# Chosen mirrored rows: one VectorE multiply-add per 128x128 tile in place of a GpSimd multiplication and a VectorE addition

## The chip, the cores and the metric

One core of one Trainium2 chip runs the whole program in one launch. The metric is the device time of that core in microseconds (us), lower is better. In the profile the engines are PE (TensorE), PEld (its weight loads), DVE (VectorE), ACT (ScalarE), POOL (GpSimd) and SP (SyncE, which here only issues transfers); DVEq, POOLq and the like are their sequencers.

## The reference, cut to what matters

Four residual layers run on 16 sequences of 512 rows of 128 features: a gated attention stand-in, a mixture of experts, an ordinary attention with 16 heads, and the same mixture of experts again. Each layer takes the layer norm of the running `x`.

```python
def _L0_attn_a_ref(x, router_w, router_b, wq, wk, wv):
    rw = jnp.einsum('bld,d->bl', x, router_w[0]) + router_b[0]
    topk_value, topk_index = jax.lax.top_k(rw, ROUTER_K)          # ROUTER_K = 128 of l = 512
    ...
    output = jnp.zeros((b, l, d), x.dtype)
    output = output.at[barange, topk_index].set(s_output)
    output = output.at[barange, topk_index].set(x[barange, l - 1 - topk_index])
    return output

x = x + _L0_attn_a_ref(_layernorm(x), ...)
x = x + _L0_ffn_ref(_layernorm(x), ...)      # each row goes to one of 8 experts
x = x + _L0_attn_b_ref(_layernorm(x), ...)
x = x + _L0_ffn_ref(_layernorm(x), ...)
```

The second `set` overwrites the first, so the first layer comes down to this: in every sequence the 128 rows with the highest router score get, added to them, the normalised row that lies mirrored in the sequence (row 511 - i for row i); all other rows stay as they are.

## The kernel before

The program runs five parts one behind the other, with a barrier of all engines between them: `setup`, `route`, `experts(0)`, `attention`, `experts(1)`. The change touches `route` alone, and what `setup` leaves for it.

`setup` holds all 8192 rows on the chip as 64 tiles of 128 rows (`tiles`, four tiles to a sequence): ACT writes the normalised rows into the first 128 columns of each tile, the input rows stay in the second 128. TensorE turns each sequence upside down with an anti-diagonal matrix, and ACT copies the result from PSUM into `mirrored` (128 partitions x 64 tiles x 128). VectorE finds the 128 highest scores per sequence and leaves `chosen` (128 partitions x 4 x 16, 1.0 for a chosen row, else 0.0), indexed by tile within the sequence and by sequence.

`route` works in 8 chunks of 8 tiles (two sequences). Its order on each engine is written out by hand:

- GpSimd multiplies the mirrored rows of a chunk by `chosen` in place, one instruction per chunk (L607 to L611), all 8 chunks ahead of everything else. It then fills the padding rows (`fill_pads`, a memset at L412 and an iota at L413), and then issues 64 indirect transfers (L619), one per tile, which scatter the finished rows to their expert's region in DRAM. Ahead of the 8 transfers of a chunk it waits for that chunk's row numbers `row_i` (L135) and its sums (L562).
- VectorE does, per chunk, `statistics` (wait for `masked`, L543 adds the masked mirrored rows to the input rows, L547 takes the statistics of the 8 tiles), 15 small steps `norms` (L90 to L110, the last writes `r_bias`), `sums` (L562) and 9 small steps `place` (L121 to L135, the last writes `row_i`). Chunks 0 and 1 have their statistics and norms first; then `chunk(r)` does the statistics of chunk r + 2, the sums of chunk r, and interleaves the norms of chunk r + 2 with the places of chunk r. `chunk(0)` is written out, chunks 1 to 5 run in a loop with the tile number in a register, and the last two chunks have only sums and places.
- ACT normalises a chunk once `r_bias` is there (L508), for the experts and for the routing scores, TensorE turns it and multiplies it with the experts' centroids, and ranks rows within their expert.
- SP sends the padding rows out as soon as they are filled.

`route` ends when the last of the 64 scatters has landed; `experts(0)` then loads its first block (L667).

Of the kernel before, what the change touches and what calls it, by code (L numbers as in the profile page):

```python
# [20 lines left out]
ALU = mybir.AluOpType  # L21
# [3 lines left out]
P = 128  # L25
B, L, D = 16, 512, 128
T = B * L
NT = T // P
TPB = L // P
# [22 lines left out]
def hold(e, sem, value, passed):  # L52

    need(e, sem, value)
    e.sem_inc(passed, 1)  # L55
# [60 lines left out]
def place_step_of(dve, i, tiles, logits, first_e, most, best, hit, rank, p_rank, p_total, taken, row_f, row_i):  # L116


    shape = (P, tiles, E)
    if i in (0, 3):  # L120
        return dve.tensor_reduce(most, logits if i == 0 else best, AX.X, ALU.max)  # L121
    if i == 1:
        return dve.tensor_tensor(best, logits, most.unsqueeze(2).broadcast_to(shape), ALU.is_equal)
    if i == 2:
        return dve.tensor_tensor(best, best, first_e.unsqueeze(1).broadcast_to(shape), ALU.mult)
    if i == 4:
        return dve.tensor_tensor(hit, best, most.unsqueeze(2).broadcast_to(shape), ALU.is_equal)
    if i == 5:
        return dve.tensor_tensor(rank, p_rank, taken.unsqueeze(1).broadcast_to(shape), ALU.add)
    if i == 6:  # L130
        dve.tensor_tensor(taken, taken, p_total, ALU.add)
        return dve.tensor_tensor(rank, rank, hit, ALU.mult)
    if i == 7:
        return dve.tensor_reduce(row_f, rank, AX.X, ALU.add)
    return dve.tensor_copy(row_i, row_f)  # L135
# [12 lines left out]
def build(nc, x, router_w, router_b, w_qkv, w_out, cent, ln_g, ln_b, w1, b1, w2, b2, rope, out):  # L148
    ctx = ExitStack()

    def sem(name):
        return ctx.enter_context(nc.semaphore(name))
# [13 lines left out]
    with ctx:  # L166
# [243 lines left out]
        def fill_pads(pool, pads, ready):  # L410

            pool.memset(pads[:, :, 0:2 * D], 0.0).then_inc(ready, 1)  # L412
            pool.iota(pads[:, :, 2 * D].bitcast(I32), [[P, pads.shape[1]]], base=T, channel_multiplier=1).then_inc(ready, 1)  # L413
# [8 lines left out]
        def route(rows, tiles, taken):  # L422
# [8 lines left out]
            CH = 8  # L431
            CHUNKS = NT // CH
            with ExitStack() as own:
# [19 lines left out]
                def s(name):  # L453
                    return sem(f"{name}0")

                masked, x1_ready, norm_done, place_step = s("masked"), s("x1_ready"), s("norm_done"), s("place_step")
                h_ready, xn_ready, sum_done = s("h_ready"), s("r_xn"), s("r_sum")
                ht_done, ht_ready, logit_done = s("ht_done"), s("ht_ready"), s("logit_done")
                rank_done = s("rank_done")
# [3 lines left out]
                with nc.Block() as block:  # L463

                    @block.sync
                    def _(sp):

                        sp.wait_ge(pad_ready, 3)
                        for each in sorted_rows:
                            dump = each[E * REGION:SORTED_ROWS, :].rearrange("(k p) d -> p k d", p=P)  # L470
                            sp.dma_start(dump, pads[:, E:E + DUMP, :]).then_inc(pads_out, 16)
                        send_pads(sp, 0, rows, pads, pads_known, pads_out)
                        sp.wait_ge(pads_out, 16 * (2 + E))
                        sp.sem_inc(passed, 1)
# [59 lines left out]
                    @block.vector  # L534
                    def _(dve):
                        dve.tensor_copy(taken[:], region_e[:]).then_inc(dv, 1)
                        dve.wait_ge(dv, 1)

                        def statistics(r):
                            eight = bass.ds(CH * r, CH)  # L540

                            dve.wait_ge(masked, r + 1)
                            dve.tensor_tensor(tiles[:, eight, D:2 * D], tiles[:, eight, D:2 * D],  # L543
                                              mirrored[:, eight, :], ALU.add).then_inc(x1_ready, 1)
                            hold(dve, x1_ready, r + 1, passed)
                            for k in range(CH):
                                last = dve.bn_stats(st[:, k, :], tiles[:, bass.ds(CH * r + k, 1), D:2 * D])  # L547
                            last.then_inc(norm_done, 1)

                        def norms(r, i):  # L550

                            eight = bass.ds(CH * r, CH)
                            dve.wait_ge(norm_done, (NORM_STEPS + 1) * r + i + 1)
                            norm_step(dve, i, st[:], mean[:], t[:], v[:], w[:], t2[:], u2[:], scale[:, :, eight],
                                      bias[:, :, eight]).then_inc(norm_done, 1)

                        def sums(r):

                            for k in range(2):
                                four = tiles[:, bass.ds(CH * r + TPB * k, TPB), D:2 * D]  # L560
                                dve.wait_ge(xn_ready, 2 * r + k + 1)
                                dve.tensor_tensor(four, four, h_f[k][:], ALU.add).then_inc(sum_done, 1)  # L562

                        def place(r, i):

                            if i == 0:
                                dve.wait_ge(logit_done, 2 * r + 2)
                            else:
                                dve.wait_ge(place_step, PLACE * r + i)
                            if i == 5:  # L570
                                dve.wait_ge(rank_done, r + 1)
                            place_step_of(dve, i, CH, p_logit[:], first_e[:], most[:], best[:], hit[:], rank[:], p_rank[:],
                                          p_total[:], taken[:], row_f[:], row_i[:, bass.ds(CH * r, CH)])\
                                .then_inc(place_step, 1)

                        def chunk(r):


                            statistics(r + 2)
                            sums(r)  # L580
                            for i in range(NORM_STEPS):
                                norms(r + 2, i)
                                if i < 5:
                                    place(r, i)
                                elif 8 <= i < 12:
                                    place(r, i - 3)

                        for r in range(2):
                            statistics(r)
                            for i in range(NORM_STEPS):  # L590
                                norms(r, i)
                        chunk(0)
                        with dve.Fori(1, CHUNKS - 2) as r:
                            chunk(r)
                        for r in range(CHUNKS - 2, CHUNKS):
                            sums(r)
                            for i in range(PLACE):
                                place(r, i)
                        dve.wait_ge(place_step, PLACE * CHUNKS)
                        make_tables(dve, Order(dve, dv, 1), tables, taken, pads_known)  # L600

                    @block.gpsimd
                    def _(pool):
                        pool.iota(tiles[:, :, 2 * D].bitcast(I32), [[P, NT]], base=0, channel_multiplier=1)\
                            .then_inc(pad_ready, 1)

                        with pool.Fori(0, B // 2) as r:  # L607
                            two = mirrored[:, bass.ds(CH * r, CH), :].rearrange("p (b j) d -> p b j d", j=TPB)
                            picked = chosen[:, :, bass.ds(2 * r, 2)].rearrange("p j b -> p b j").unsqueeze(3)
                            pool.tensor_tensor(two, two, picked.broadcast_to((P, 2, TPB, D)), ALU.mult)\  # L610
                                .then_inc(masked, 1)  # L611
                        fill_pads(pool, pads, pad_ready)
                        hold(pool, pad_ready, 3, passed)

                        for i in range(NT):
                            if i % CH == 0:
                                hold(pool, place_step, PLACE * (i // CH + 1), passed)
                                hold(pool, sum_done, 2 * (i // CH + 1), passed)
                            pool.indirect_dma_start(rows, bass.IndirectOffsetOnAxis(row_i[:, i:i + 1], 0),  # L619
                                                    tiles[:, i, :], None).then_inc(sent, 16)  # L620
                        pool.wait_ge(sent, 16 * NT)
                        pool.sem_inc(passed, 1)
# [875 lines left out]
        with ExitStack() as first:  # L1498
            tiles = sb("tiles", [P, NT, ROW], to=first)
            mirrored = sb("mirrored", [P, NT, D], to=first)  # L1500
            chosen = sb("chosen", [P, TPB, B], to=first)
# [34 lines left out]
```

## Time and profile before

| | us |
|---|---|
| median of 3 runs | 1564.96 |
| lowest and highest run | 1564.83, 1572.15 |
| profiled execution | 1568.97 |
| its span, first to last instruction | 1567.2 |
| busy: PE, PEld, DVE, ACT, POOL | 1246.7, 666.0, 1215.1, 1023.4, 637.4 |
| `route`, from its first instruction on POOL to the first load of `experts(0)` | 85.82 to 219.00 |

A row of a timeline gives the start of an instruction (or of several of one kind merged, "x8") in us from the start of the span, its duration in us, its engine, its line and what it reads and writes, and in brackets the idle time ahead of it with what ended it. A row that groups a line gives the count, the busy time in us and the mean duration in ns. Spans on POOL are rough. The engines' busy shares over the whole program say little on `route`, which is less than a tenth of it, so the rows come from its own stretch.

### The profile page before, as it was taken

What the parts mean: (1) busy time and instruction counts of PE and PEld (TensorE: products, weight loads), DVE (VectorE), ACT (ScalarE), POOL (GpSimd) and SP (SyncE); (2) the same over time, 40 slices, a digit from 0 to 9 for tenths busy, and PEclk for the clock granted to TensorE, in tenths of its full rate; (3) what the DMA queues carried; (4) which work ended last, traced back from release to release, by engine and by line L of the source; (5) the groups of instructions that cost most, each with busy time, mean ns of one, the idle gap of its engine ahead of it and who ended that gap; (6) DMA issues with size and microseconds to landing.
All of it is one profiled execution on the core that took longest, in us unless ns stands there. A gap on an engine that the chain in (4) does not pass through costs nothing. (4 is left out here: it accounts for less than half of the span.)

```text
span 1567.2 us, 37399 instructions
## 1 busy us (share of the span) xinstructions
PE 1246.7 (80%) x9119; PEld 666.0 (42%) x9120; DVE 1215.1 (78%) x3674; ACT 1023.4 (65%) x2323; POOL 637.4 (41%) x637
## 2 busy tenths in 40 slices
PE   0416439993589999999989989989999998828997
PEld 0415439993223333333323323333333332218997
DVE  7788526665699999999989989999999997145664
ACT  4418415551217888888878878878888887724654
POOL 2256735556134413524614614614633611043554
PEclk9955559996559999999999999999999999958998
DMA  7012323331000000000000000000000000023332
GB/s 229 0 54 73 126 80 97 103 103 47 13 1 15 16 2 16 29 16 16 29 17 17 29 17 16 29 18 15 29 23 2 22 23 16 8 68 92 103 102 68
DMA packets 59963, 69.67 MB, mean 44 GB/s; under 512 B 8939, under 2 KB 49188, under 8 KB 59812
## 3 DMA queue, kind: packets, MB, share of 16 engines
q1 hardware_dynamic: 47808, 40.50, 9.2%
q0 software_dynamic: 10752, 26.30, 5.0%
q8 instruction: 67, 1.10, 0.3%
q10 hardware_dynamic: 1252, 1.08, 0.3%
q14 instruction: 84, 0.69, 0.2%
HBM read 36.57 MB, written 30.49 MB: 43 GB/s over the span
## 5 line engine op out<-in xcount | busy, mean ns | idle before, releaser
L1097 DVE TENSOR_REDUCE neg<-p_max 128x1 f32<-128x512 f32 x1024 | 674.4, 678 | 74.2 <-PE p_max L1384 70.7
L1271 ACT ACTIVATE prob<-p_s 128x512 f32<-128x512 f32 x1024 | 582.1, 606 | 164.1 <-PE p_s L1345 154.7
L1384 PE MATMUL p_max<-k_t,q_t 64*128 64x512 bf16 x1024 | 344.6, 400 | 51.9 <-DVE neg L1097 38.7
L1345 PE MATMUL p_s<-q_t,k_t 64*128 64x512 bf16 x1024 | 356.2, 389 | 11.7 <-ACT prob L1271 10.7
L763 ACT ACTIVATE hid<-p_hid,pack 128x128 f32<-128x128 f32 x576 | 164.3, 368 | 187.9 <-PE p_hid L723 187.8
L1359 PE MATMUL p_o<-prob,val 128*32 128x512 f32 x2048 | 275.4, 609 | 9.5 <-ACT o_t L1277 6.4
L1384 PEld LDWEIGHTS p_max<-k_t,q_t 64*128 64x128 bf16 x1024 | 75.4, 94 | 352.9 <-DVE neg L1097 291.0
L1009 POOL COPY val<-qkv 128x512 f32<-128x512 f32 x16 | 10.1, 631 | 397.7 <-PE p_o L1359 384.8
L678 DVE COPY w_blk<-w_sb 128x512 f32 x144 | 61.6, 428 | 130.1 <-PE p_hid L723 85.8
L732 PE MATMUL p_res<-w_sb,hid 128*128 x1152 | 155.0, 278 | 2.9 <-issue 1.9
L723 PE MATMUL p_hid<-xn_t,w_blk 128*128 128x128 f32 x1152 | 155.6, 279 | 0.0
L723 PEld LDWEIGHTS p_hid<-xn_t,w_blk 128*128 128x128 f32 x1152 | 143.4, 196 | 0.5 <-issue 0.4
L732 PEld LDWEIGHTS p_res<-w_sb,hid 128*128 128x128 f32 x1152 | 140.5, 192 | 6.6 <-issue 5.4
L1345 PEld LDWEIGHTS p_s<-q_t,k_t 64*128 64x128 bf16 x1024 | 84.3, 93 | 90.7 <-ACT prob L1271 86.1
L772 POOL DMA_INDIRECT x<-res,x_ids x72 | 72.6, 1008 | 84.6 <-DVE res L690 77.9
L772 POOL DMA_INDIRECT out_dram<-res,x_ids x72 | 70.9, 985 | 87.4 <-DVE res L690 80.5
L1024 POOL DMA_INDIRECT sorted<-image,x_row x64 | 62.6, 978 | 95.6 <-DVE x_row L135 81.0
L1266 ACT ACTIVATE q_t<-p_b 128x512 bf16<-128x512 bf16 x128 | 78.8, 616 | 30.3 <-PE p_b L1371 30.3
L716 PE MATMUL p_xn<-ident,x_blk 128*128 128x128 f32 x144 | 40.6, 282 | 60.9 <-DMA x_blk<-sorted 60.9
L619 POOL DMA_INDIRECT sorted<-tiles,row_i x64 | 69.0, 1078 | 36.3 <-issue 34.4
L1359 PEld LDWEIGHTS p_o<-prob,val 128*32 128x32 f32 x2048 | 41.4, 108 | 82.1 <-issue 67.5
L1414 PE MATMUL p_b<-wt,hn_t 128*128 128x384 f32 x128 | 67.0, 609 | 4.6 <-ACT qkv L1227 2.9
(235 smaller groups left out, 1915.7 us busy)
## 6 DMA issues: line engine op xcount, KB each, us to landing
x_blk<-sorted SPq DMA_DIRECT2D x144, 128.5 KB, 2.0
xb<-x SPq DMA_DIRECT2D x16, 256.0 KB, 3.4
xr<-x SPq DMA_DIRECT2D x16, 256.0 KB, 3.1
q_t<-neg_t SPq DMA_DIRECT2D x192, 4.0 KB
sorted<-pads SPq DMA_DIRECT2D x2, 1028.0 KB, 7.0
w_sb<-in_L_ffn_W_dram SPq DMA_DIRECT2D x1, 2048.0 KB, 10.2
x<-res,x_ids POOLq DMA_INDIRECT x72, 2.3
out_dram<-res,x_ids POOLq DMA_INDIRECT x72, 2.3
```

Source lines behind the costliest of these rows:

```text
L619: pool.indirect_dma_start(rows, bass.IndirectOffsetOnAxis(row_i[:, i:i + 1], 0), tiles[:, i, :], None).then_inc(sent, 16)
L723: last = pe.matmul(p_hid[k % 2][:, c, :], w1_blk[:, k % 2, c * P:(c + 1) * P], xn_t[:, k % 2, :], start=True, stop=True)
L732: last = pe.matmul(p_res[k % 2][:, 0:D], hid[:, k % 2, c, :], w2_sb[:, bass.ds(e * FC + c, 1), :], start=(c == 0), stop=(c == FC - 1))
L763: last = act.activation(hid[:, k % 2, c, :], p_hid[k % 2][:, c, :], ACT.Relu, bias=b1_t[:, bass.ds(e * FC + c, 1)])
L772: pool.indirect_dma_start(dst, bass.IndirectOffsetOnAxis(ids[:, k % RING:k % RING + 1], 0), res[:, k % RING, :], None).then_inc(out_sent[k ...
L1097: dve.tensor_reduce(neg[:, j, 2 * g + a:2 * g + a + 1], max_bank(n)[:], AX.X, ALU.max, negate=True)\
L1266: act.activation(q_t[par][:, g, :], p_bb[:, 0:L], ACT.Copy).then_inc(query_ready, 1)
L1271: act.activation(prob[s % 2][:, k, :], p_s[k % 2][:], ACT.Exp, scale=SCALE)\
L1345: pe.matmul(p_s[k % 2][:], k_t[par][rows, h // 2, t * P:(t + 1) * P], q_t[par][rows, h // 2, :], start=True, stop=True).then_inc(s_done, 1)
L1359: last = pe.matmul(p_o[VW * j:VW * (j + 1), :], val[par][:, at:at + VW], prob[s % 2][:, j, :], start=(t == 0), stop=(t == TPB - 1))
L1384: pe.matmul(max_bank(n)[:], q_t[par][slot(a), g, j * P:(j + 1) * P], k_t[par][slot(a), g, :], start=True, stop=True).then_inc(max_done, 1)
L1414: pe.matmul(p_b[:, 0:3 * D], hn_t[:, j * P:(j + 1) * P], wt[:, 0:3 * D], start=True, stop=True).then_inc(qkv_done, 1)
```

## The change

In `route` alone the chosen mirrored rows are added by VectorE in one instruction per tile, which multiplies the tile's mirrored rows by that tile's column of `chosen` (one number per partition, read from memory) and adds the input rows. GpSimd's 8 multiplications, their loop and the semaphore `masked` are gone. Where a chunk had one VectorE addition over 8 tiles, it now has 8 multiply-adds over one tile each; only the last signals `x1_ready`.

```diff
-                masked, x1_ready, norm_done, place_step = s("masked"), s("x1_ready"), s("norm_done"), s("place_step")
+                x1_ready, norm_done, place_step = s("x1_ready"), s("norm_done"), s("place_step")
...
                         def statistics(r):
-                            eight = bass.ds(CH * r, CH)
-
-                            dve.wait_ge(masked, r + 1)
-                            dve.tensor_tensor(tiles[:, eight, D:2 * D], tiles[:, eight, D:2 * D],
-                                              mirrored[:, eight, :], ALU.add).then_inc(x1_ready, 1)
+                            for n in range(CH):
+                                one = bass.ds(CH * r + n, 1)
+                                last = dve.scalar_tensor_tensor(tiles[:, one, D:2 * D], mirrored[:, one, :],
+                                                                chosen[:, n % TPB, bass.ds(2 * r + n // TPB, 1)],
+                                                                tiles[:, one, D:2 * D], ALU.mult, ALU.add)
+                            last.then_inc(x1_ready, 1)
                             hold(dve, x1_ready, r + 1, passed)
...
-                        with pool.Fori(0, B // 2) as r:
-                            two = mirrored[:, bass.ds(CH * r, CH), :].rearrange("p (b j) d -> p b j d", j=TPB)
-                            picked = chosen[:, :, bass.ds(2 * r, 2)].rearrange("p j b -> p b j").unsqueeze(3)
-                            pool.tensor_tensor(two, two, picked.broadcast_to((P, 2, TPB, D)), ALU.mult)\
-                                .then_inc(masked, 1)
                         fill_pads(pool, pads, pad_ready)
```

On GpSimd, at the start of `route`, the program order is this (lines of before with a minus, of after with a plus; an unmarked line is in both):

```order
-L602 UNCONDITIONAL_BRANCH
-L604 IOTA tiles 128x64
-L607 UNCONDITIONAL_BRANCH
-L607 ISA
-L610 ISA
-L610 TENSOR_TENSOR mirrored<-mirrored,chosen 128x1024
-L607 REGISTER_ALU
-L607 COMPARE_AND_BRANCH
+L603 UNCONDITIONAL_BRANCH
+L605 IOTA tiles 128x64
 L412 MEMSET pads 128x16x256
 L413 IOTA pads 128x16
```

The loop of multiplications is out, and the memset of the padding rows stands right behind the first iota.

On VectorE, in the loop over chunks 1 to 5, the same stretch from the loop's head to the first statistics, before:

```order
L593 UNCONDITIONAL_BRANCH
L593 ISA
L543 ISA [waits masked0]
L543 ISA
L543 TENSOR_TENSOR tiles<-tiles,mirrored 128x8x128
L547 BN_STATS st<-tiles 128x6 [waits x1_ready0]
L547 ISA
L547 BN_STATS st<-tiles 128x6
```

and after (of the 8 multiply-adds the last two are shown):

```order
L542 ISA x2
L542 SCALAR_TENSOR_TENSOR tiles<-mirrored,chosen,tiles 128x128
L542 ISA x2
L542 SCALAR_TENSOR_TENSOR tiles<-mirrored,chosen,tiles 128x128
L49 REGISTER_ALU
L548 BN_STATS st<-tiles 128x6 [waits x1_ready0]
L548 BN_STATS st<-tiles 128x6 x7
```

In the loop each multiply-add has two register instructions of VectorE's sequencer ahead of it; those between the statistics are gone, and so is the wait for GpSimd.

## Rows read from the trace of the kernel before

**Rows 1.** Stretches: length; busy PE, PEld, DVE, ACT, POOL; granted clock; DMA share; GB/s.

```profile
80.00:120.00 40.00, 6.21 (x31) 5.61 (x32) 35.06 (x95) 9.20 (x24) 19.80 (x11) 0.51 0.17 53
160.00:200.00 40.00, 15.67 (x109) 14.34 (x108) 17.66 (x77) 15.15 (x38) 30.55 (x32) 0.50 0.38 125
```

**Rows 2.** Timeline around the end of `route`, all engines.

```profile
209.98 0.97 POOL L619 DMA_INDIRECT sorted<-tiles,row_i  x1 [0.31 <-issue]
219.00 6.48 SPq L667 DMA_DIRECT2D x_blk<-sorted  x6
```

**Rows 3.** The scatters as a group, and single ones from POOL's timeline.

```profile
L619 POOL DMA_INDIRECT sorted<-tiles,row_i x64 | 69.0, 1078 | 36.3 <-issue 34.4 <-DVE row_i L135 1.5 <-DVE tiles L562 0.3
122.74 1.98 POOL L619 DMA_INDIRECT sorted<-tiles,row_i  x1 [17.05 <-issue]
131.99 1.81 POOL L619 DMA_INDIRECT sorted<-tiles,row_i  x1 [0.30 <-issue]
134.11 0.97 POOL L619 DMA_INDIRECT sorted<-tiles,row_i  x1 [0.30 <-issue]
135.38 1.50 POOL L619 DMA_INDIRECT sorted<-tiles,row_i  x1 [0.30 <-issue]
```

**Rows 4.** POOL's timeline at the start of `route`.

```profile
85.82 0.25 POOL L604 IOTA tiles<- 128x64 int32 x1 [29.88 <-POOLq L222]
86.13 15.99 POOL L610 TENSOR_TENSOR mirrored<-mirrored,chosen  x8
102.07 3.50 POOL L412 MEMSET pads<- 128x4096 f32 x1
```

**Rows 5.** VectorE's timeline, chunk 0.

```profile
85.85 0.24 DVE L536 COPY taken<-region_e 128x8 f32<-128x8 f32 x1 [0.45 <-PEq L222]
88.15 2.84 DVE L543 TENSOR_TENSOR tiles<-tiles,mirrored 128x1024 f32<-128x1024 f32 x1 [2.06 <-POOL mirrored L610]
91.14 1.65 DVE L547 BATCH_NORM_STATS2 st<-tiles 128x6 f32<-128x128 f32 x8 [0.15 <-DVE tiles L543]
92.83 1.83 DVE L90 TENSOR_TENSOR r_mean<-st 128x8 f32<-128x8 f32 x1
94.58 0.16 DVE L91 TENSOR_TENSOR r_t<-st 128x8 f32<-128x8 f32 x1
94.66 1.88 DVE L92 TENSOR_TENSOR r_v<-st 128x8 f32<-128x8 f32 x1
100.31 5.29 DVE L100 TENSOR_SCALAR r_w<-r_v 128x8 f32<-128x8 f32 x1
```

**Rows 6.** VectorE's timeline, chunk 1, the start of chunk 2, and two later rows.

```profile
107.83 1.22 DVE L543 TENSOR_TENSOR tiles<-tiles,mirrored 128x1024 f32<-128x1024 f32 x1
110.87 0.17 DVE L90 TENSOR_TENSOR r_mean<-st 128x8 f32<-128x8 f32 x1
114.18 1.22 DVE L543 TENSOR_TENSOR tiles<-tiles,mirrored 128x1024 f32<-128x1024 f32 x1
121.50 0.17 DVE L135 CAST row_i<-row_f 128x8 int32<-128x8 f32 x1
131.73 1.23 DVE L543 TENSOR_TENSOR tiles<-tiles,mirrored  x1 [0.64 <-issue]
140.66 1.22 DVE L543 TENSOR_TENSOR tiles<-tiles,mirrored  x1 [0.60 <-issue]
```

**Rows 7.** VectorE's timeline in `experts(0)`: operations on a 128x128 tile.

```profile
302.70 0.41 DVE L680 TENSOR_SCALAR xn_t<-p_xn,pack 128x128 f32<-128x128 f32 x1
303.02 0.28 DVE L683 TENSOR_TENSOR x_blk<-x_blk,b_sb 128x128 f32<-128x128 f32 x1
```

**Rows 8.** Start of `attention`: one memset of POOL, and VectorE beside memsets.

```profile
379.22 3.53 POOL L950 MEMSET stack<- 128x4096 bf16 x1
382.61 0.16 DVE L1066 TENSOR_TENSOR t_b<-st_b 128x4 f32<-128x4 f32 x1
375.81 3.50 DVE L1048 COPY taken<-region_e 128x8 f32<-128x8 f32 x1 [9.48 <-PEq L658]
```

## The prediction, made before the changed kernel was run

> **What bounds the kernel now.** I read the stretches first, since only `route` changes. The chain of waits that the page prints covers only the end of the program, so it says nothing here. In the late part of `route` POOL is busy for 30.55 of 40 us and VectorE for 17.66; in the early part it is the other way round, 35.06 for VectorE and 19.80 for POOL [rows 1]. So `route` has two limits in turn. From 122.74 to the end POOL sends 64 scatters, each 0.3 us behind the last, and the next stage loads its first block 8 us after the last of them [rows 2, 3]; every us by which the first scatter starts earlier, or by which the 64 get shorter, moves all that follows. Before 122.74 the limit is VectorE's chain to the first row numbers: statistics and norms of chunks 0 and 1, statistics of chunk 2, then `row_i` at 121.50 [rows 6].
>
> Next, the two timelines of that early part, side by side. POOL's eight multiplications fill 86.13 to 102.12, and the memset of the padding rows 102.07 to 105.57 [rows 4]. In the same time VectorE's chunk 0 crawls: the first addition waits 2.06 us for a product and then takes 2.84 us where the next takes 1.22; steps of 8 numbers take 1.83, 1.88 and 5.29 us where such a step takes 0.17 in chunk 1; only the statistics keep their pace [rows 5, 6]. A short step ends whenever one of POOL's multiplications ends. So POOL's work doesn't merely feed VectorE, it holds it. From the end of `taken` (86.09) to the start of chunk 1's addition (107.83) chunk 0 takes 21.7 us; chunk 1, from its addition to chunk 2's, takes 114.18 - 107.83 = 6.35 us [rows 5, 6].
>
> **The change, part by part.**
>
> Removed: POOL's 15.99 us of multiplication. None of it is on the scatters' path by itself, all of it is on VectorE's, by the holding. POOL has nothing else to do before the first scatter but the memset, so it is idle in the freed time. SP's transfer of the padding rows moves forward with the memset; the DMA engines have nothing else then, and I cost it at nothing.
>
> Added: 64 multiply-adds on 128x128 tiles in place of 8 additions of 1.22 us. No row shows this form. From below, an addition of two such tiles in SBUF without a number per partition takes 0.28 us; from above, a scaling with two such numbers, its input in PSUM, takes 0.41 us [rows 7]. The multiply-add has one such number, so I take the middle, 0.34. The next operation starts 0.08 us before the end of the last (302.70 + 0.41 against 303.02) [rows 7], so eight last 7 x 0.26 + 0.34 = 2.16 us; by the ends 7 x 0.20 + 0.28 = 1.68 and 7 x 0.33 + 0.41 = 2.72. Against 1.22 that is 0.94 us more per chunk (0.46 to 1.50). In the loop each has two register instructions ahead of it; the statistics lose theirs, and I count that as even.
>
> Chunk 0 in the new order: the multiply-adds start behind `taken`, at 86.15, and end at 88.31. The statistics follow after 0.15 and take 1.65 [rows 5], to 90.11; the norms of chunk 1 take 114.18 - 110.87 = 3.31 from their first step to the next chunk's start [rows 6], so chunk 1 starts at 93.45 with 0.03 between. It was 107.83: 14.4 us earlier. Chunks 1 and 2 then cost 0.94 us more each ahead of `row_i`, so the first scatter comes 12.5 us earlier, at 110.2.
>
> The memset now stands directly behind POOL's first iota, at about 86.1, beside these multiply-adds. The rows of a like place: while a memset of the same size ran from 379.22, an addition of two SBUF tensors on VectorE took 0.16 us, but a copy beside the memset ahead of it took 3.50 [rows 8]. A multiply-add has two SBUF inputs, like the addition, so I let it pass; by 90.1, when the first scaling step of the norms comes, the memset is over (86.1 + 3.5 = 89.6). The Trainium skill, "SBUF — State Buffer", section "Who interferes with whom", states it as a rule: an instruction of VectorE with two SBUF inputs contends with a GpSimd instruction that reads SBUF and not with one that only writes it. The trace agrees, with the 0.16 us beside the memset and the 1.83 us beside a multiplication; were every GpSimd instruction in the way, the sum would be 9.0 instead of 12.5, the second rival below.
>
> The scatters themselves: 64 took 69.0 us, and undisturbed one takes 0.97, so 69.0 - 62.1 = 6.9 us are lost. A scatter that starts while VectorE runs one of its long additions lasts until that addition ends and about 0.85 us more: the one that started at 131.99, while L543 ran from 131.73 to 132.96, took 1.81; the first, at 122.74, took 1.98 and the one at 135.38, beside L562, 1.50. The scatter at 134.11, with no long addition running at its start, took 0.97 [rows 3, 6]. Five chunks meet L543 in the loop, at about 0.8 us each, 4.0 in all. With eight short operations in its place the loss may go to almost nothing (the scatter gets in between two of them), which gives back at most 3 to 4 us; or the whole row of them shuts it out. In that case a scatter falls into it 0 to 1.27 us after its start (the interval of the scatters), so it loses 2.16 - 0.64 = 1.5 us on average, 7.6 in all, 3.6 more than now. I take no change, between the two.
>
> What is late next: nothing. VectorE's loop takes 140.66 - 131.73 = 8.93 us per chunk [rows 6] and would take 9.9; POOL needs at least 8 x 1.27 = 10.2 per chunk, so it stays behind VectorE and covers the 0.94 us of chunks 3 to 7. That cover is thin: it is gone when the eight take more than 1.22 + 1.27 = 2.5 us, and each us beyond costs up to five.
>
> The sum is 12.5 us off the profiled execution: span 1567.2 to 1554.7, execution 1568.97 to 1556.5. That execution lies 4.0 us above the median of 1564.96, and nothing in the change acts on that distance, so I carry the 12.5 over to the median: 1552.5.
>
> **The rivals.** A measurement of this kernel can tell about 0.5%, 7.8 us, from no change.
>
> 1. The scatters slip in between the multiply-adds. For it: during POOL's multiplications one of them got its turn between two short VectorE steps that stood directly behind each other, L91 and L92 at 94.58 and 94.66 [rows 5]. Against it: a 128-wide operation holds its inputs longer than an 8-wide one. It would give back 3 us more: 1549.5.
>
> 2. The memset catches the start. `taken` is a copy, the kind that a memset did hold for 3.50 us [rows 8], and it stands beside the iota with the memset now directly behind it; L100, waiting at the end of the last multiplication, lost to the memset and took 5.29 us [rows 4, 5]. Against it: the copy at 375.81 got its turn between two memsets that followed each other without a gap [rows 8]. It costs 3.5 us: 1556.0.
>
> 3. The multiply-adds shut the scatters out, 3.6 us, or 6 us with the upper price of 2.72: 1556 to 1560 with the later start that goes with it.
>
> 4. Slower than before. The multiply-adds in the loop, with their register instructions and their number from memory, cost more than any row shows, and shut the scatters out too. With b for the length of eight, the first scatter moves by 3b - 19.0 and the five meetings by 5 x (b - 0.64) - 4.0; the sum is 8b - 26.2, nothing at b = 3.28, or 0.41 us per operation. At 0.45 each (b = 3.6) the kernel is 2.6 us slower: 1567.5. Against it: the dearest row steps by 0.33.
>
> 5. The gain is made and given back. The stages behind `route` start at the lower of the clock's two levels (0.50, 1.2 GHz, in the rows of `route`) [rows 1]; should the rise come at another place in their work, some us of matrix work run at half the speed, which could take back half of it: about 1558.
>
> **How the numbers follow.** The forecast as worked out has a chance of 0.45, rival 1 0.20, rival 2 0.14, rival 3 0.13, rival 5 0.05, rival 4 0.03. The forecast and rival 1 lie more than 7.8 us below the median, rival 2 too but narrowly, rival 3 half: faster 0.79, same 0.18, slower 0.03. The range: the low end is rival 1 with the low price of the multiply-add (1.5 us less) and a little scatter, 1547; the high end takes in rivals 2 and 3 and part of the 7 us by which one of the three runs lies above the others: 1561.
>
> **What would show it.** Right, if in the profile after the first multiply-add starts near 86.1, chunk 0's short norm steps all take about 0.17, chunk 1 starts near 93.5, the first scatter is at about 110 and the last near 197.5, and the load of `experts(0)` at about 206.5. The price is right if a multiply-add takes 0.28 to 0.41 and eight 1.7 to 2.7. Rival 2 shows as `taken` or a first multiply-add of about 3.5 us, rivals 1 and 3 in how many scatters take over 1.2 us and how long. If VectorE still holds at long steps with POOL idle, the reading of the first 20 us is wrong, and so is the prediction.

## The result, and the profile after

The changed kernel takes 1554.06 us (median of 5 runs, 1551.43 to 1554.62) against 1564.96, 10.9 us less. The ratio worked out from all the runs is 0.9918 with a 95% interval of 0.9898 to 0.9939; that of the two medians alone, 0.9930, lies in it. The forecast was 1552.5. Its profiled execution took 1554.23 us, span 1552.4.

VectorE's timeline of the changed kernel at the start of `route`; the columns are those of the rows before (start, duration, engine, line, operation). These rows answer to [rows 5, 6].

```profile
85.80 3.66 DVE L536 COPY taken<-region_e 128x8 f32<-128x8 f32 x1 [0.44 <-PEq L222]
89.50 2.19 DVE L542 SCALAR_TENSOR_TENSOR tiles<-mirrored,chosen,tiles 128x128 f32<-128x128 f32 x8
91.84 1.65 DVE L548 BATCH_NORM_STATS2 st<-tiles 128x6 f32<-128x128 f32 x8
93.52 0.17 DVE L90 TENSOR_TENSOR r_mean<-st 128x8 f32<-128x8 f32 x1
...
94.36 0.17 DVE L100 TENSOR_SCALAR r_w<-r_v 128x8 f32<-128x8 f32 x1
...
96.83 2.18 DVE L542 SCALAR_TENSOR_TENSOR tiles<-mirrored,chosen,tiles 128x128 f32<-128x128 f32 x8
...
112.43 0.17 DVE L135 CAST row_i<-row_f 128x8 int32<-128x8 f32 x1
...
113.42 2.37 DVE L542 SCALAR_TENSOR_TENSOR tiles<-mirrored,chosen,tiles  x8 [0.32 <-issue]
...
123.32 2.39 DVE L542 SCALAR_TENSOR_TENSOR tiles<-mirrored,chosen,tiles  x8 [0.51 <-issue]
```

The long steps of chunk 0 are gone: L90 takes 0.17 where it took 1.83, L100 0.17 where it took 5.29 [rows 5]. Eight multiply-adds take 2.19 us (2.16 was worked out). New is the first row: the copy `taken` takes 3.66 us where it took 0.24. POOL's timeline shows beside what:

```profile
85.78 0.25 POOL L605 IOTA tiles<- 128x64 int32 x1 [29.87 <-POOLq L222]
85.91 3.54 POOL L412 MEMSET pads<- 128x4096 f32 x1
...
113.66 1.17 POOL L615 DMA_INDIRECT sorted<-tiles,row_i  x1 [24.12 <-issue]
115.14 0.97 POOL L615 DMA_INDIRECT sorted<-tiles,row_i  x1 [0.30 <-issue]
...
117.69 1.96 POOL L615 DMA_INDIRECT sorted<-tiles,row_i  x1 [0.31 <-issue]
...
123.77 1.05 POOL L615 DMA_INDIRECT sorted<-tiles,row_i  x1 [0.30 <-issue]
...
127.67 1.89 POOL L615 DMA_INDIRECT sorted<-tiles,row_i  x1 [0.30 <-issue]
...
199.23 0.97 POOL L615 DMA_INDIRECT sorted<-tiles,row_i  x1 [0.30 <-issue]
```

The memset now starts before the iota has ended, and the copy ends with it, at 89.46. The first scatter comes 9.1 us earlier (113.66 against 122.74), the last 10.8 us earlier (199.23 against 209.98) [rows 2, 3]. So 9.1 us were won ahead of the scatters and 1.7 within them. The scatters that start beside the multiply-adds (113.66, 123.77) take 1.17 and 1.05, where they took 1.98 and 1.81; those beside the sums (117.69, 127.67) now take 1.96 and 1.89, where the one of [rows 3] took 1.50.

The load of `experts(0)` shows that `route` handed on all of it, 208.06 against 219.00 [rows 2], 10.9 us:

```profile
208.06 13.77 SPq L663 DMA_DIRECT2D x_blk<-sorted  x9
```

The two profiled spans lie further apart than that, 14.8 us. The other 3.9 lie in stages that the change doesn't touch; from the start of `attention` to the first load of `experts(1)` the profiles of this study take between 1031 and 1039 us. A few us are therefore read in `route` itself, below: as the time from POOL's iota at the start of `route` to the first scatter (36.9 us before, 27.9 after), and from the start of the first scatter to that of the last (87.2 and 85.6).

### The profile page after: what moved, and what is told of

It is laid out like the page before. It is cut to its first block and busy times, and to the rows that moved or that the text cites. A ratio compares the mean times of both kernels' runs of the same rounds, so it can differ in the third digit from the quotient of the medians.

```text
span 1552.4 us, 37453 instructions
## 1 busy us (share of the span) xinstructions
PE 1244.5 (80%) x9119; PEld 666.6 (43%) x9120; DVE 1214.2 (78%) x3730; ACT 1023.3 (66%) x2323; POOL 618.3 (40%) x629
## 5 line engine op out<-in xcount | busy, mean ns | idle before, releaser
L615 POOL DMA_INDIRECT sorted<-tiles,row_i x64 | 67.3, 1052 | 43.3 <-issue 41.5
```

## The experiments

Each run was timed beside the kernel before on its own chip, so ratios are compared and not times. The runs with idle memsets and with the constant factor ran once each, and only their traces are read.

**Idle products.** Is it the holding that was removed, or only the wait for the products? GpSimd's multiplications are put back where they stood, but nobody reads their result.

```diff
+                        with pool.Fori(0, B // 2) as r:
+                            two = mirrored[:, bass.ds(CH * r, CH), :].rearrange("p (b j) d -> p b j d", j=TPB)
+                            picked = chosen[:, :, bass.ds(2 * r, 2)].rearrange("p j b -> p b j").unsqueeze(3)
+                            pool.tensor_tensor(spare[:, bass.ds(CH * r, CH), :].rearrange("p (b j) d -> p b j d", j=TPB), two,
+                                               picked.broadcast_to((P, 2, TPB, D)), ALU.mult).then_inc(spared, 1)
                         fill_pads(pool, pads, pad_ready)
```

> The changed kernel with GpSimd's eight multiplications put back ahead of the memset, into a spare buffer that nobody reads and nobody waits for. Theory (holding): VectorE's chunk 0 is held as before, its short steps or its multiply-adds take up to 1.9 us each until the multiplications end near 102, the first scatter comes at 121 to 125 and the time is 1561 to 1567, about as before. Rival (what was won is the wait for the products, since no engine depends on them any more): first scatter near 113.7, time near 1554.

Timelines of VectorE and POOL in this run:

```profile
86.31 15.50 DVE L544 SCALAR_TENSOR_TENSOR tiles<-mirrored,chosen,tiles 128x128 f32<-128x128 f32 x8
104.00 1.13 DVE L94 TENSOR_SCALAR r_mean<-r_mean 128x8 f32<-128x8 f32 x1
...
86.33 15.32 POOL L613 TENSOR_TENSOR spare<-mirrored,chosen  x8
101.60 3.51 POOL L412 MEMSET pads<- 128x4096 f32 x1
124.69 1.17 POOL L622 DMA_INDIRECT sorted<-tiles,row_i  x1 [19.47 <-issue]
```

The ratio is 0.9996 (0.9977 to 1.0014): all of the gain is gone, with no engine waiting for the products. VectorE's eight multiply-adds take 15.50 us beside eight multiplications, one to each. The theory stands, and the wait as the cause falls.

**Idle memsets.** The same with GpSimd busy for as long, but writing only: eight memsets of 128x2048 in place of the multiplications.

```diff
+                        for r in range(8):
+                            if r:
+                                pool.wait_ge(spared, r)
+                            pool.memset(spare[:], 0.0).then_inc(spared, 1)
                         fill_pads(pool, pads, pad_ready)
```

> The changed kernel with eight memsets of 128x2048 into a spare buffer, about 1.8 us each, ahead of the memset of the padding rows: GpSimd is as busy as with the multiplications, but reads nothing. Theory (write-only work holds VectorE's copies and scalings, not what has two SBUF inputs): the multiply-adds of chunk 0 take 2.2 us, its additions 0.17; of its norm steps only the scalings L94, L100, L101 and L103 and what waits behind them are held, up to 2 us each and 3.5 beside the last memset; first scatter at 114 to 121. Rival (any GpSimd work holds everything): multiply-adds take 10 us or more, as beside the idle products (15.5), first scatter at 123 or later.

VectorE's and POOL's timelines:

```profile
85.78 1.96 DVE L538 COPY taken<-region_e 128x8 f32<-128x8 f32 x1 [0.44 <-PEq L222]
87.78 2.19 DVE L544 SCALAR_TENSOR_TENSOR tiles<-mirrored,chosen,tiles 128x128 f32<-128x128 f32 x8
93.57 1.62 DVE L100 TENSOR_SCALAR r_w<-r_v 128x8 f32<-128x8 f32 x1
...
85.89 14.86 POOL L613 MEMSET spare<- 128x2048 f32 x8
116.46 1.17 POOL L621 DMA_INDIRECT sorted<-tiles,row_i  x1 [12.14 <-issue]
```

The multiply-adds keep their 2.19 us; the copy (1.96 us) and scalings such as L100 (1.62) are held, and the first scatter comes 30.7 us after the iota, 2.8 later than in the changed kernel. The Trainium skill, "SBUF — State Buffer", section "Who interferes with whom", says that an instruction of VectorE with two SBUF inputs contends only with GpSimd work that reads SBUF, while copies and scalings can take the shared pair of ports. The trace agrees: 15.50 us beside reading work, 2.19 beside writing work of about the same length (15.32 and 14.86 us).

**Memset behind `taken`.** The changed kernel, with one wait on GpSimd.

```diff
+                        pool.wait_ge(dv, 1)
                         fill_pads(pool, pads, pad_ready)
```

> The changed kernel, but GpSimd waits for the copy `taken` before it fills the padding rows. Theory: the memset held the copy (3.66 us in the changed kernel, 85.80 to 89.46) and nothing else; with the wait the copy takes about 0.2, the multiply-adds start near 86.1 although the memset now runs beside them (two SBUF inputs against a write only), the first scatter comes 3.4 us earlier, near 110.2, and the time is about 1550.5. Rival: a memset holds the multiply-adds too; then they start or end near 89.7, the first scatter stays near 113.7 and the time near 1554.

Timelines:

```profile
86.27 2.19 DVE L542 SCALAR_TENSOR_TENSOR tiles<-mirrored,chosen,tiles 128x128 f32<-128x128 f32 x8
...
86.29 3.51 POOL L412 MEMSET pads<- 128x4096 f32 x1
110.44 1.17 POOL L616 DMA_INDIRECT sorted<-tiles,row_i  x1 [20.53 <-issue]
```

The multiply-adds run beside the memset at full speed, and the first scatter comes 24.5 us after the iota, 3.4 earlier than in the changed kernel. The memset held the copy and nothing else. The time cannot show 3.4 us: the ratio is 0.9908 (0.9875 to 0.9941) against 0.9918.

**Plain addition.** What do the eight instructions cost, and what do they give the scatters? The old addition over 8 tiles takes their place.

```diff
-                            for n in range(CH):
...
-                            last.then_inc(x1_ready, 1)
+                            eight = bass.ds(CH * r, CH)
+                            dve.tensor_tensor(tiles[:, eight, D:2 * D], tiles[:, eight, D:2 * D],
+                                              mirrored[:, eight, :], ALU.add).then_inc(x1_ready, 1)
```

> The changed kernel with VectorE's old addition over 8 tiles in place of the eight multiply-adds; the multiplication by `chosen` is left out altogether, so every mirrored row is added. Theory: an addition of 1.22 in place of 2.18 us in chunks 0 to 2 brings the first scatter 2.9 us forward, to about 110.8; but the scatters meet five long additions in the loop again, at 0.7 to 1.0 us each in place of 0.1, so first to last scatter takes 87 to 89 us in place of 85.6 and the time is about 1552.5 to 1554. Rival (the length of the scatters has nothing to do with the form of the addition): first to last 85.6, time 1551.

Timelines:

```profile
110.56 1.23 DVE L541 TENSOR_TENSOR tiles<-tiles,mirrored  x1 [0.19 <-issue]
...
110.93 1.90 POOL L612 DMA_INDIRECT sorted<-tiles,row_i  x1 [21.22 <-issue]
114.41 1.55 POOL L612 DMA_INDIRECT sorted<-tiles,row_i  x1 [0.30 <-issue]
```

The first scatter comes 25.0 us after the iota, 2.9 earlier than in the changed kernel: 3 x 0.96, the price of the multiply-adds in chunks 0 to 2. First to last scatter is 87.1 us, 1.5 more than in the changed kernel: the form of this step does act on the scatters. The ratio is 0.9930 (0.9902 to 0.9958).

**Split sums.** If short instructions let a scatter in, the sums should be split as well.

```diff
-                                four = tiles[:, bass.ds(CH * r + TPB * k, TPB), D:2 * D]
                                 dve.wait_ge(xn_ready, 2 * r + k + 1)
-                                dve.tensor_tensor(four, four, h_f[k][:], ALU.add).then_inc(sum_done, 1)
+                                for j in range(TPB):
+                                    one = tiles[:, bass.ds(CH * r + TPB * k + j, 1), D:2 * D]
+                                    last = dve.tensor_tensor(one, one, h_f[k][:, j:j + 1, :], ALU.add)
+                                last.then_inc(sum_done, 1)
```

> The changed kernel with each of the two sums of a chunk done as four additions over one tile in place of one over four. Theory (a scatter that starts beside VectorE's two-input work waits for the instruction that runs, not for the row of them): the scatters of 1.9 us beside the sums go down to 1.0 to 1.2, first to last scatter takes 80.5 to 82 us in place of 85.6; the first scatter comes 0.4 us later; time about 1550. Rival (eight additions in a row shut a scatter out as two do): first to last 85.6 or more, time 1554.5 or more.

```profile
118.08 1.69 DVE L564 TENSOR_TENSOR tiles<-tiles,h_f 128x128 f32 x8
...
118.28 2.36 POOL L617 DMA_INDIRECT sorted<-tiles,row_i  x1 [0.31 <-issue]
...
139.37 2.56 POOL L617 DMA_INDIRECT sorted<-tiles,row_i  x1 [0.30 <-issue]
```

It is the other way round. The scatter ends 0.87 us after the whole row of eight (119.77), and first to last is 87.3 us. That short instructions let a scatter in by being short is refuted; the ratio is 0.9935 (0.9917 to 0.9954).

**Four runs on what lets a scatter in.** The eight sums start 0.20 us apart, the multiply-adds 0.26 to 0.29. The first of the four puts each small sum behind one of the statistics, which have one input:

```diff
                             for k in range(CH):
                                 last = dve.bn_stats(st[:, k, :], tiles[:, bass.ds(CH * r + k, 1), D:2 * D])
+                                if sums_of is not None:
+                                    if k % TPB == 0:
+                                        dve.wait_ge(xn_ready, 2 * sums_of + k // TPB + 1)
+                                    one = tiles[:, bass.ds(CH * sums_of + k, 1), D:2 * D]
+                                    total = dve.tensor_tensor(one, one, h_f[k // TPB][:, k % TPB:k % TPB + 1, :], ALU.add)
+                                    if k % TPB == TPB - 1:
+                                        total.then_inc(sum_done, 1)
```

> The changed kernel with the two sums of a chunk done as eight additions over one tile (as in the run with split sums), but each placed behind one of the eight statistics, which have one input each. Theory (a scatter gets in where VectorE leaves a gap of 0.1 to 0.2 us between two instructions with two inputs in SBUF, whatever their number): the scatters beside the sums take 1.0 to 1.3 us instead of 1.9, first to last scatter 81 to 82.5 us instead of 85.6; the first scatter comes 0.4 us later (16 x 0.2 us against 1.65 + 1.27); time 3 to 4 us below the changed kernel's. Rival (only an operand read as one number per partition lets a scatter in): the scatters wait for the end of the row, 2 us and more, first to last 85 to 89 us, time as the changed kernel's or above.

Of its 64 scatters none took over 1.36 us; the busy time of the group falls from 67.3 to 64.6, and first to last to 83.7, 1.8 less than in the changed kernel. About 1 us is lost to waits for row numbers, because VectorE's loop (10.6 us per chunk in the two rows below) now takes longer than eight scatters (10.2). Its rows of two following chunks, and a scatter that waits for row numbers:

```profile
124.63 2.35 DVE L542 SCALAR_TENSOR_TENSOR tiles<-mirrored,chosen,tiles  x8 [0.65 <-issue]
135.18 2.36 DVE L542 SCALAR_TENSOR_TENSOR tiles<-mirrored,chosen,tiles  x8 [0.59 <-issue]
...
156.54 0.97 POOL L621 DMA_INDIRECT sorted<-tiles,row_i  x1 [0.89 <-DVE row_i L135]
```

The ratio is 0.9925 (0.9893 to 0.9957). The other three ask what sets the multiply-adds apart from the split sums. First a constant as the factor:

```diff
-                                                                chosen[:, n % TPB, bass.ds(2 * r + n // TPB, 1)],
+                                                                1.0,
```

> The changed kernel with the constant 1.0 in place of the column of `chosen` as the factor of the multiply-adds: the same instruction without a number per partition from memory, with the masking left out. Theory (the pointer costs about 0.06 us per instruction, and that is the gap in which a scatter gets in): eight take about 1.7 us instead of 2.18, the first scatter comes about 1.4 us earlier, and the scatters that start beside them in the loop take 1.7 to 2.4 us, as beside the split sums, instead of 1.0 to 1.2. Rival (the multiply-add as such lets a scatter in): they stay at 1.0 to 1.2.

Eight take 1.71 us in chunk 0 and 2.05 in the loop. So the number read per partition costs (2.19 - 1.71) / 8 = 0.06 us each, as estimated. The scatters beside them stay at 1.06 to 1.22 us, so the pointer doesn't let them in. The same with VectorE's loop written out, which takes the starts to 0.20 us apart:

```diff
-                        with dve.Fori(1, CHUNKS - 2) as r:
+                        for r in range(1, CHUNKS - 2):
                             chunk(r)
```

> The run with the constant factor (masking left out), with VectorE's loop written out, so that no register instruction stands between the multiply-adds and each starts 0.20 us after the last, as in the split sums; in the loop it was 0.25. Theory (it is the distance of the starts that lets a scatter in, not the form of the instruction): scatters beside the multiply-adds take 1.4 to 2.4 us. Rival (a multiply-add lets a scatter in, an addition doesn't): they stay at 1.05 to 1.25.

```profile
120.37 1.70 DVE L542 SCALAR_TENSOR_TENSOR tiles<-mirrored,tiles 128x128 f32<-128x128 f32 x8
...
121.31 1.00 POOL L615 DMA_INDIRECT sorted<-tiles,row_i  x1 [0.30 <-issue]
```

The scatter starts in the middle of the eight and takes 1.00; three others beside such rows take 0.99 to 1.28. The slowest, 1.31, started 0.46 us before its row's end, too late to tell. So it isn't the distance of the starts either. Last, the split sums written as multiply-adds by 1.0:

```diff
-                                    last = dve.tensor_tensor(one, one, h_f[k][:, j:j + 1, :], ALU.add)
+                                    last = dve.scalar_tensor_tensor(one, one, 1.0, h_f[k][:, j:j + 1, :], ALU.mult, ALU.add)
```

> The run with split sums (eight additions in a row, which shut a scatter out for 2.4 us), with each addition written as a multiply-add with the constant 1.0: the same operands, the same length, the same 0.20 us between starts, the same result. Theory (the form of the instruction decides: a multiply-add lets a scatter in between two, an addition doesn't): scatters beside the sums 1.0 to 1.3 us, first to last scatter 82 to 84 us instead of 87.3. Rival (it lies in the operands or in the place of the sums): 2.3 us and more, 87.3.

```profile
117.99 1.69 DVE L564 SCALAR_TENSOR_TENSOR tiles<-tiles,h_f 128x128 f32 x8
...
118.18 2.36 POOL L617 DMA_INDIRECT sorted<-tiles,row_i  x1 [0.31 <-issue]
```

Nothing changes against the additions: 2.36 us again, the ratio 0.9935 (0.9911 to 0.9959). So it isn't the form of the instruction. Nor are the operands enough (`tiles` first and `h_f` second, against `mirrored` first and `tiles` second): in the run with split sums the last two chunks have the same additions, 0.20 us apart, in rows of four with idle time between them, and a scatter that starts beside such a row does get in:

```profile
168.22 0.90 DVE L564 TENSOR_TENSOR tiles<-tiles,h_f 128x128 f32<-128x128 f32 x4 [1.17 <-ACT tiles L508]
168.27 1.08 POOL L617 DMA_INDIRECT sorted<-tiles,row_i  x1 [0.30 <-issue]
```

A second one, at 176.03, takes 1.04; the run with multiply-adds by 1.0 has 1.09 and 1.03 there. What is left is the length of the row and what stands ahead of it in the chunk. That wasn't tried and stays open.

**Both edits, and the loop written out.** The changed kernel again, the two useful edits together, and these with the loop over chunks 1 to 5 written out, on one chip.

> The changed kernel itself, beside the next two on one chip: first scatter near 113.7, first to last scatter 85.6 us, time about 0.8% below the kernel before.

> The changed kernel with both edits: GpSimd waits for `taken` ahead of the memset, and the sums stand between the statistics. Theory (the two are independent): first scatter near 110.8 (3.3 us earlier, 0.4 later), first to last 83.7 us as with the sums alone, so 5 us below the changed kernel. Rival (the start is earlier but the scatters then wait for VectorE, whose loop takes 10.8 us per chunk): first to last 85 or more, 3 us below.

> The run with both edits, with VectorE's loop over chunks 1 to 5 written out. Theory (with the sums between the statistics VectorE's 10.8 us per chunk, over the 10.2 that eight scatters need, is what keeps first to last scatter at 83.7): without the loop's branch and registers VectorE takes 9.9 to 10.1 per chunk, first to last 81.3 to 82.5 us, 1 to 2 us below the run with both edits. Rival (the scatters lose the rest beside single instructions): 83.7, the same time.

| | iota to first scatter, us | first to last scatter, us | first load of `experts(0)`, us | ratio, interval |
|---|---|---|---|---|
| changed kernel again | 27.9 | 85.6 | 208.46 | 0.9937 (0.9912 to 0.9962) |
| wait and sums | 24.9 | 84.0 | 203.90 | 0.9923 (0.9901 to 0.9944) |
| and loop written out | 24.9 | 81.5 | 201.45 | 0.9884 (0.9867 to 0.9901) |

The last scatter and the hand-over of the fastest version:

```profile
L622 POOL DMA_INDIRECT sorted<-tiles,row_i x64: 965/969/1299, 110.8 to 192.3; - x64
...
201.45 1.52 SPq L670 DMA_DIRECT2D x_blk<-sorted  x2
```

In `route` the pair brings 4.6 us (5 were expected) and the loop 2.5 more (1 to 2). Of these 2.5, 1.2 is waits for row numbers that are gone, and 1.2 is shorter scatters (64.5 to 63.3 us in all). The pair's interval overlaps with that of the changed kernel, so by time alone it isn't told apart; the third version's lies below that of the changed kernel on the same chip, so it is faster than both kernels.

## Why the prediction was right, and the steps of it that missed

The range, the sign and the likeliest outcome (faster by more than 7.8 us) held, and the time is 1.6 us above the forecast. That it is so near is in part luck: the first scatter came 3.4 us later than forecast (113.66 against 110.2), the scatters took 1.7 us less, and the two misses partly cancel. By its own steps:

- **What bounds the kernel**: shown. GpSimd's reading work held VectorE, and putting it back as idle work takes the whole gain away.
- **The price of the multiply-add**: 0.34 to 0.35 us each and 2.19 for eight, against 0.34 and 2.16; in the loop 2.37 to 2.39. VectorE's loop takes 133.21 - 123.32 = 9.9 us per chunk, as worked out. The first scatter moves by 2.9 us when the old addition comes back.
- **The memset lets the start pass**: this step failed, in its first instruction. The multiply-adds did pass, as the addition of [rows 8] let expect. That row had only 0.14 us in common with its memset; the run with the wait shows it for the whole row of eight. But the copy `taken` ahead of them didn't: 3.66 us. With the loop of multiplications gone the memset starts at 85.91 in place of a product at 86.13, and the copy, which ended at 86.09, no longer fits in between. This was rival 2, priced at 3.5 us; the run with the wait gives 3.4. The first scatter moved by 9.1 us, and rival 2's sum was 9.0.
- **No change in the scatters**: missed by 1.7 us, towards rival 1, by two effects that partly cancel. Beside the multiply-adds the loss falls from the 4.0 us of the prediction to 1.17 + 1.05 + 1.01 + 1.02 + 1.02 - 5 x 0.97 = 0.4. Beside the sums the loss rises, because the scatters now meet them at another moment: 1.96 + 1.89 + 1.89 + 1.90 + 1.90 - 4.85 = 4.7, against 1.57 + 1.50 + 1.50 + 1.49 + 1.49 - 4.85 = 2.7 before. The prediction had no term for the sums. The rows of one chunk's sums, the first before and the second after the change:

```profile
134.74 1.27 DVE L562 TENSOR_TENSOR tiles<-tiles,h_f 128x512 f32 x2
127.42 1.27 DVE L563 TENSOR_TENSOR tiles<-tiles,h_f 128x512 f32 x2
```

  Before, the scatter started 0.64 us after the start of the sums (135.38), after the change 0.25 us (127.67). Both end 0.87 us behind the end of the sums, so the one that starts sooner lasts longer.
- **Nothing is late next**: right for the changed kernel. The thin cover that it named was used up in the run with the sums between the statistics, where the scatters waited for VectorE.
- So two rivals came true at once, with opposite signs: 12.5 - 3.5 + 1.7 = 10.7 us, where the medians and the first load of `experts(0)` both give 10.9.

## What to carry to other kernels

Before moving work off an engine that isn't the limit, look whether it holds the limiting one: steps of 0.17 us that last as long as another engine's instruction show it, and idle work put back in its place tests it. Taking an instruction away also moves what stood behind it; here the copy beside the GpSimd memset paid 3.4 us for that (3.66 against 0.24), and a wait ahead of the memset gave it back. Where unchanged stages move by more than the change is worth, read the change between two events of its own stage.

## What was not expected of the hardware

- A scatter issued by GpSimd gets in between multiply-adds on `mirrored` and `tiles` (0.99 to 1.28 us at starts 0.20 us apart) but, when it starts near their beginning, waits out a whole row of eight sums on `tiles` and `h_f` (2.36 to 2.56 us), written as additions or as multiply-adds. Beside rows of four of the same sums it gets in (1.03 to 1.09 us). The cause is open.
- The scatters do wait for VectorE's additions in SBUF (1.90 beside 1.23 us of L541 in the run with the plain addition). The Trainium skill, "SBUF — State Buffer", section "Who interferes with whom", infers that an addition of two tensors doesn't stall GpSimd's transfers, since an addition takes only the read side of the shared ports and writing descriptors needs the write side. These runs differ from that, and the measurement decides. What the scatter waits for there was not tested.
